# Top-2 layer in 32 full tiles of eight blocks and 7 half tiles of four blocks in place of 39 tiles of eight

**Profile.** How to read it: one execution, slowest core, us unless ns; L and a number is a source line. 1 busy time by engine, 2 the same in 40 slices (tenths; PEclk the granted TensorE clock), 3 DMA queues, 4 the chain that set the end, 5 groups by cost and what they waited for, 6 DMA issues and landing times.

```text
span 378.7 us, 11184 instructions
## 1 busy us (share of the span) xinstructions
PE 363.5 (96%) x2702; PEld 328.6 (87%) x2702; DVE 298.4 (79%) x854; ACT 244.3 (65%) x587; POOL 222.1 (59%) x593
## 2 busy tenths in 40 slices
PE   4999999999999999999999999999988999999996
PEld 3767767787999999999999999999988999997884
DVE  3799977878688888888888888888876888884443
ACT  4433324357777777777777777778676888856550
POOL 6345446767677777777777777777066552007600
PEclk9999999999999999999999999999999999999999
DMA  8999800003000000000000000000560000000212
GB/s 231 345 264 314 242 1 2 0 3 87 3 1 1 0 0 0 0 0 0 0 0 0 0 0 0 0 0 0 125 130 3 0 0 0 0 0 3 85 57 83
DMA packets 20610, 18.73 MB, mean 49 GB/s; under 512 B 4862, under 2 KB 16167, under 8 KB 20519
## 3 DMA queue, kind: packets, MB, share of 16 engines
q1 hardware_dynamic: 20416, 18.24, 17.7%
q10 hardware_dynamic: 144, 0.26, 0.2%
q0 software_dynamic: 32, 0.00, 0.0%
HBM read 15.59 MB, written 2.92 MB: 49 GB/s over the span
## 4 chain that ended last, share of the span: by engine, by line
PE 62%; issue 17%; DVE 10%; POOL 6%; DVEq 3%; ACT 1%; POOLq 0%; ACTq 0%
PE ps L1250 18%; PE ps L1240 10%; PE ps L1242 10%; PE ps L1241 10%; POOL hid_lo L418 5%; DVE hid_buf L1005 4%; DVE arena L1019 3%; PE ps L1384 2%; PE ps L1381 2%; PE ps L1341 2%; PE ps L1221 2%; DVEq L311 1%; DVE late L1013 1%; PE ps L1372 1%; PE ps L1130 1%
## 5 line engine op out<-in xcount | busy, mean ns | idle before, releaser
L1250 PE MATMUL ps<-hid_buf,slot_down 128*128 128x256 f32 x312 | 92.2, 378 | 0.0
L923 DVE TENSOR_TENSOR hid_buf<-ps,act_buf 128x256 f32<-128x256 f32 x156 | 61.5, 413 | 26.4 <-ACT act_buf L601 26.2
L418 POOL TENSOR_TENSOR hid_lo<-hid_buf,hid_hi 128x512 fp32r<-128x512 f32 x32 | 45.5, 1421 | 36.7 <-DVE hid_hi L845 36.6
L601 ACT ACTIVATE act_buf<-ps 128x256 f32<-128x256 f32 x156 | 55.2, 377 | 9.7 <-PE ps L1242 7.8
L1240 PE MATMUL ps<-x_hi,slot_hi 128*128 128x256 f32 x160 | 59.2, 370 | 0.9 <-DVE slot_lo L917 0.9
L1240 PE MATMUL ps<-x_hi,shared_hi 128*128 128x256 f32 x152 | 56.4, 371 | 0.0
L435 POOL COPY slot_x<-arena 128x32 f32 x238 | 56.0, 283 | 0.0
L933 DVE SCALAR_TENSOR_TENSOR x<-ps,w_skill,x 128x32 f32 x312 | 55.3, 234 | 0.3 <-PE ps L1250 0.3
L445 POOL TENSOR_TENSOR x_lo<-slot_x,x_hi 128x256 fp32r<-128x256 f32 x39 | 29.4, 753 | 32.1 <-ACT x_hi L576 32.1
L1250 PEld LDWEIGHTS ps<-hid_buf,slot_down 128*128 128x128 f32 x312 | 47.9, 189 | 0.2
L1242 PE MATMUL ps<-x_lo,slot_hi 128*128 128x256 f32 x160 | 44.9, 281 | 0.0
(11 more groups left out here) (193 smaller groups left out, 898.9 us busy)
## 6 DMA issues: line engine op xcount, KB each, us to landing
skill_gu<-masked_weight SPq DMA_DIRECT2D x3, 768.0 KB
arena<-in_x_dram SPq DMA_DIRECT2D x8, 256.0 KB, 5.5
skill_gu<-n_L_cond_skill_gate_dram SPq DMA_DIRECT2D x1, 2048.0 KB, 9.9
skill_gu<-in_L_cond_skill_up_dram SPq DMA_DIRECT2D x1, 2048.0 KB, 11.1
out_dram<-l_w SPq DMA_DIRECT2D x8, 256.0 KB, 2.3
arena<-in_L_cond_W_down_dram SPq DMA_DIRECT2D x1, 1024.0 KB, 15.3
masked_weight<-arena SPq DMA_DIRECT2D x1, 768.0 KB, 5.0
arena<-in_L_cond_weight_dram SPq DMA_DIRECT2D x1, 512.0 KB, 10.8
```

Of the source, the lines that this page charges most:

```text
L418: nc.gpsimd.tensor_tensor(hid_lo[:, j, :], wide_hid[:, j, :], hid_hi[:, j, :].bitcast(F32), ALU.subtract).then_inc(hid_split, 1)
L601: nc.scalar.activation(act_buf[:, q, :], ps[:, G_BANK + q, 0:UNIT], ACT.Gelu_apprx_tanh).then_inc(act_done, 1)
L923: V.tensor_tensor(hid_buf[:, q, :], ps[:, G_BANK + q, UNIT:2 * UNIT], act_buf[:, q, :], ALU.mult).then_inc(hid_ready, 1)
L1250: T.matmul(ps[:, Y_BANK + j, 0:KC], slot_dn[j][:, bass.ts(c, D)], hid_buf[:, c, :], start=c == 0, stop=c == C0 - 1).then_inc(dn_done, 1)
```

**Starting point.**

- time, median of 3 runs: 380.46 us (379.69 to 380.79)
- span of the profiled execution: 378.7 us
- TensorE matmul busy: 363.5 us, 96%
- TensorE weight load busy: 328.6 us, 87%
- VectorE busy: 298.4 us, 79%
- ScalarE busy: 244.3 us, 65%
- GpSimd busy: 222.1 us, 59%
- mean granted TensorE clock: 0.999

**Reference program.**

```python
def _gemma_mlp(x, gate_w, up_w, down_w):        # 128 -> 512 -> 128
    g = jnp.einsum('bsh,hi->bsi', x, gate_w)
    u = jnp.einsum('bsh,hi->bsi', x, up_w)
    return jnp.einsum('bsi,ih->bsh', jax.nn.gelu(g, approximate=True) * u, down_w)

rw = jax.nn.softmax(router_logits, axis=-1)     # 128 blocks x 8 experts
w, sel = jax.lax.top_k(rw, 2)
w = w / w.sum(axis=-1, keepdims=True)
dense_w = zeros((128, 8)).at[arange(128)[:, None], sel].add(w)
out = sum over experts e of dense_w[:, e] * _gemma_mlp(x, skill_gate[e], skill_up[e], skill_down[e])
out = out + _gemma_mlp(x, shared_gate, shared_up, shared_down)
x = x + out
```

**Patch.** The 256 pairs now go to 32 full tiles of eight blocks and 7 half tiles of four, 284 places instead of 312. For each expert the count is rounded up to a multiple of four; the part of it that is a multiple of eight goes to full tiles, what remains to half tiles, and what the half tiles don't hold goes to spare full tiles. VectorE works the places out with more small operations (`count_terms`, `set_positions`). The half tiles run first in the stage. Their gate, up and down products are plain fp32 matmuls of 128 columns, with no split of x or of weights: ScalarE copies the expert's gate and up weights, VectorE its down weights, and GpSimd gathers the four blocks. A half tile has two units in place of four. The preparation of full tile 0 (weights, split, rounding) moves from the shared stage into the half tiles, and four transposes of later weights (`turn_w`) move with it. The full tiles are unchanged.

```diff
@@ -48,8 +48,12 @@
     BK, BT = 8, 4
     KC, TC = BK * S, BT * S
     BX = 6
-    NK = (2 * B + E * (BK - 1)) // BK
-    NE = NK + NK % 2
+    NF = 2 * B // BK
+    NH = E - 1
+    NS = NF + NH
+    HALVES = NF * BK // BT + NH
+    assert BK == 2 * BT and 2 * B % BK == 0
+    NE = HALVES + HALVES % 2
     NT = (B + E * (BT - 1)) // BT
     TOK = B * S
     NB = B + BK
...
@@ -154,6 +163,9 @@
                                 for part, shared in (("hi", shared_hi), ("lo", shared_lo)))
             slot_dn = [layer_0.enter_context(nc.sbuf_tensor(f"slot_down{j}", [P, DN], F32)) for j in range(2)]
         slots = sb("slots", [P, max(2 * (GU + DN), 4 * L1_S)])
+        half_gu = [slots[:, 0:GU], slots[:, GU:2 * GU]] + [late[:, k * GU:(k + 1) * GU] for k in (0, 1, 0, 1, 0)]
+        half_dn = [slots[:, 2 * GU + (1 - h % 2) * DN:2 * GU + (2 - h % 2) * DN] for h in range(NH)]
+        assert NH == 7
         slot_l1 = [slots[:, q * L1_S:(q + 1) * L1_S] for q in range(4)]
         slot_x = [sb(f"slot_x{j}", [P, KC]) for j in range(2)]
         slot_x_hi, slot_x_lo = ([v[:, 0, bass.ts(j, KC)] for j in range(2)] for v in (x_hi, x_lo))
...
+            def gather_half(h):
+
+                cols = load_regs(pool, cols_of[0:1, QF + h * BT:QF + (h + 1) * BT], (NB - 1) * S)
+                if h >= GR:
+                    pool.wait_ge(gu_done, U_H + 2 * (h - GR) + 2)
+                for m in range(BT):
+                    copy = nc.gpsimd.tensor_copy(half_x[h % GR][:, bass.ts(m, S)], xT[:, bass.ds(cols[m], S)])
+                copy.then_inc(half_filled, 1)
+
             pool.wait_ge(tables_ready, 1)
             pool.wait_ge(pads_cleared, 2)
-            cols = tile_cols(pool, 0)
+            pool.wait_ge(turned, SH_T)
             for c in range(C0):
                 split_hidden((SH_T - 1) * C0 + c, c % 2)
-                if c == 0:
-                    gather_x(0, cols, range(BK // 2))
-                if c == 1:
-                    gather_x(0, cols, range(BK // 2, BK)).then_inc(x_filled, 1)
-                if c == 2:
-                    split_tile_x(0, 0)
+                if c < 2:
+                    gather_half(c)
+            gather_half(2)
+            gather_half(3)
+            gather_x(0, tile_cols(pool, 0)).then_inc(x_filled, 1)
+            for h in range(GR, NH):
+                gather_half(h)
+            split_tile_x(0, 0)
             gather_x(1, tile_cols(pool, 1)).then_inc(x_filled, 1)
             next_tile(1, 1, first=True)
-            with pool.Fori(1, (NK - 1) // 2) as i:
+            with pool.Fori(1, NF // 2 - 1) as i:
                 for j in range(2):
                     next_tile(2 * i + j, j)
-            next_tile(NK - 1, 0, gather=False)
+            next_tile(NF - 2, 0)
+            next_tile(NF - 1, 1, gather=False)
 
 
             def gather_l1(t, cols):
...
+            def fill_half(h):
+                expert, = tile_experts(act, NF + h, 1)
+                nc.scalar.activation(half_gu[h], skill_gu[:, bass.ds(expert, 1), :], ACT.Copy).then_inc(half_gu_filled, 1)
 
...
@@ -587,13 +626,11 @@
                 gelu_shared((SH_T - 1) * C0 + c, c % 2)
                 for n in range(2 * c + 1, 2 * c + 3):
                     move_w(n)
-
                 if c == 1:
                     act.wait_ge(skills_loaded, 48)
-                    expert, = tile_experts(act, 0, 1)
-                    fill_hi(0, expert)
-                if c == 2:
-                    round_tile_x(0, 0)
+                    fill_half(0)
+                if c == 3:
+                    fill_half(1)
 
 
             def gelu(u, q):
...
+            def half_tiles():
+
+                for u in range(2 * NH):
+                    gelu(U_H + u, u % 4)
+                    if u in (0, 1, 5, 7, 9):
+                        fill_half((0, 1, 5, 7, 9).index(u) + 2)
+                    if 2 <= u < 2 + N_W - 9:
+                        move_w(9 + u - 2)
+                    if u == 8:
+                        fill_hi(0, tile_experts(act, 0, 1)[0])
+                    if u == 10:
+                        round_tile_x(0, 0)
+
...
+                step(V.tensor_scalar(cnt_up, count_sb[:, 2 * E:4 * E], float(BT - 1), None, ALU.add))
+                V.tensor_scalar(cnt_full, cnt_up[:, E:2 * E], -BK, None, ALU.bitwise_and)
+                step(V.tensor_scalar(cnt_pad, cnt_up, -BT, None, ALU.bitwise_and))
+
+            pair = "p (k e) -> p k e"
+            rank, own, less_full, less_half = (sums[:, 2 * n:2 * n + 2] for n in range(4))
+            less_l1, full = sums[:, 8:9], sums[:, 9:10]
+
+            def count_terms():
+
+                both = cnt_full.unsqueeze(1).to_broadcast([P, 2, E])
+                V.tensor_tensor(cnt_half, cnt_pad[:, E:2 * E], cnt_full, ALU.subtract)
+                V.tensor_tensor(terms[:, 0:2 * E], count_sb[:, 0:2 * E], onehot, ALU.mult)
+                V.tensor_tensor(terms[:, 2 * E:4 * E].rearrange(pair, e=E), both, onehot.rearrange(pair, e=E), ALU.mult)
+                V.tensor_tensor(terms[:, 4 * E:6 * E].rearrange(pair, e=E), both, smaller.rearrange(pair, e=E), ALU.mult)
+                step(V.tensor_tensor(terms[:, 8 * E:9 * E], cnt_pad[:, 0:E], sm[0], ALU.mult))
+                V.tensor_copy(terms[:, 9 * E:10 * E], cnt_full)
+                step(V.tensor_tensor(terms[:, 6 * E:8 * E].rearrange(pair, e=E),
+                                     cnt_half.unsqueeze(1).to_broadcast([P, 2, E]), smaller.rearrange(pair, e=E), ALU.mult))
+                step(V.tensor_reduce(sums, terms.rearrange("p (n e) -> p n e", e=E), AX_X, ALU.add))
+
+            def set_positions():
+
+                V.tensor_scalar(limit, full, float(2 * B), 0.5, ALU.max, ALU.mult)
+                V.tensor_scalar(twice, less_half, 2.0, full, ALU.mult, ALU.add)
+                V.tensor_tensor(own_less, own, less_full, ALU.add)
+                V.tensor_tensor(past, rank, own, ALU.subtract)
+                V.tensor_tensor(in_full, rank, less_full, ALU.add)
+                step(V.tensor_tensor(pos[:, 2:3], rank[:, 0:1], less_l1, ALU.add))
+                step(V.scalar_tensor_tensor(base, full, 0.5, limit, ALU.mult, ALU.add))
+                step(V.scalar_tensor_tensor(moved, less_half, base, twice, ALU.add, ALU.min))
+                step(V.tensor_tensor(moved, moved, own_less, ALU.subtract))
+                step(V.scalar_tensor_tensor(moved, past, 0.0, moved, ALU.is_ge, ALU.mult))
+                step(V.tensor_tensor(pos[:, 0:2], moved, in_full, ALU.add))
+
+            iota_first = iota_q.rearrange("p (t m) -> p t m", m=BT)[:, :, 0]
...
             work_shared(2, 0, 0)
             positions()
             work_shared(2, 0, 1)
+            count_terms()
             work_shared(2, 0, 2)
+            set_positions()
             work_shared(2, 0, 3)
             places(0)
             work_shared(3, 1, 0)
...
+            def out_half(h):
+
+                cols = load_regs(dve, cols_of[0:1, NF * BK + h * BT:NF * BK + (h + 1) * BT], (NB - 1) * S)
+                dve.wait_ge(dn_done, U_H + 2 * h + 2)
+                dve.wait_ge(tile_out, T_H + h)
+                for m in range(BT):
+                    dst = x1[:, bass.ds(cols[m], S)]
+                    q = NF * BK + h * BT + m
+                    ins = V.scalar_tensor_tensor(dst, ps[:, Y_BANK + h % 2, bass.ts(m, S)], w_skill[:, q:q + 1], dst,
+                                                 ALU.mult, ALU.add)
+                ins.then_inc(tile_out, 1)
+
...
@@ -940,45 +1023,71 @@
                 if fill:
                     expert, = tile_experts(dve, t + 1, 1)
                 for c in range(C0):
-                    if first and c % 2 == 0:
-                        dve.wait_ge(hid_split, SH_T * C0 - 1 + c // 2)
+                    if first and c < 2:
+                        dve.wait_ge(dn_done, U_K - 1 + c)
                     hidden(C0 * t + (U_K + c), c)
                     if c == 0 and fill:
                         dve.wait_ge(hi_filled, t + 2)
                         split_half(1 - j, gate, expert).then_inc(gate_filled, 1)
                     if c == 1 and first:
                         split_half(1 - j, slice(I, GU), expert).then_inc(up_filled_dve, 1)
+                        out_half(NH - 1)
                     if c == 1 and not first:
                         cols = tile_cols(dve, t - 1)
                     if c >= 2 and not first:
                         out_skill(t - 1, 1 - j, cols, c - 2)
-                if first:
-                    out_shared(SH_T - 1, 1)
+
+            def fill_half_dn(h):
+
+                expert, = tile_experts(dve, NF + h, 1)
+                if h >= 2:
+                    dve.wait_ge(dn_done, U_H + 2 * h - 2)
+                V.tensor_copy(half_dn[h].rearrange("p (c d) -> p c d", d=D),
+                              skill_dn[:, bass.ds(expert * C0, C0), :]).then_inc(half_dn_filled, 1)
+
+            def half_tiles():
+
+                expert, = tile_experts(dve, 0, 1)
```

(148 more changed lines are left out.)

25 lines of the change are left out of this document (13 added, 12 removed).

**Outcome.** Faster: a run takes 2.9% less time than it did.

The changed kernel takes 370.0 us (median of 4 runs, 368.16 to 370.71) against 380.62 us for the kernel before on the same chip (4 runs, 379.69 to 381.19). The ratio is 0.971, with a 95% interval of 0.968 to 0.974: 10.6 us faster.

A forecast was written before the change was run, and what follows sets the result against it. The prediction took TensorE to bound the top-2 stage: 380.46 us less 13.9 for cheaper tiles, plus 1.5 for stalls and 1.0 for place arithmetic, gave 369.1 us, range 366.0 to 373.5.

The forecast's parts named there:

- The main mechanism: Top-2 stage: seven full tiles of 4.44 us become half tiles of 2.46 us, taking 13.9 us off TensorE's path.
- the stall expected in the half tiles: Half tiles of the top-2 stage: VectorE has less slack, with splits and register loads on top, costing TensorE 1.5 us.
- the place arithmetic: Shortly before a busy VectorE stretch: a dozen more small operations, 2 us in all, 1 us of it reaching the end.
- 2.19: VectorE's us per half tile: two products of 0.412, four adds of 0.234, one weight copy put at 0.43.
- The way that was feared most: Half tiles bound by copies, products and adds, 4.7 us each; about 383 us; slower by over 0.3% given chance 0.03.

**Why the prediction was nearly right, and which of its terms were off.**

The forecast was 369.1 us and 370.0 was measured. The main mechanism, seven cheaper TensorE slots on the path, was right. The terms around it were not: the stall expected in the half tiles didn't come, the place arithmetic cost nearly three times what was put down, and a loss in the last part was not in the sum. That the total came within 0.9 us is partly luck, since these misses nearly cancelled.

**The main cause: seven TensorE slots became cheaper.** The reasoning was that the stage is bound by TensorE, that a full tile costs 4.44 us and a half tile 2.46, and that seven times the difference, 13.9 us, lies on the path. All of it held but the sizes: a full tile costs 4.57 us and a half tile 2.68, a difference of 1.89 us and 13.2 us in all. Both sizes were counts in a window. The full tile was read from 36 products that fell into 40 us and counted as nine tiles, though tiles start 4.57 us apart; in the same window of the changed kernel 34 fell. The half tile was read from 39 matmul records in 4 us of the top-1 layer, but that view counts records which reach into the window at either end too: there as in the half tiles, 12 such records take 1.34 us from start to start. Two runs with fewer slots bear both prices out: two full tiles fewer in the kernel before took 9.5 us off it, 9.2 in the stage; two half tiles fewer in the changed kernel, with the preparation of the first full tile moved forward, took 5.0 us off the stage, 5.6 without the longer wait that this made. The stage as a whole went from 181.7 to 169.1 us.

**The wrong step: stalls in the half tiles.** 1.5 us of TensorE stall were expected there, as VectorE seemed to have little slack and two weight splits of 1.39 us each had to fit in. Instead TensorE ran without a gap until one wait of 0.45 us at the first full tile, and a wait of 0.89 us for the same kind of split, which stood ahead of the stage before, went away: a gain of 0.4 us, not a loss of 1.5. The split's price was taken from the steady loop, where GpSimd is at the other half of the weights at the same time. Before, and then in the half tiles of the changed kernel:

```profile
182.72 1.29 POOL L440 TENSOR_TENSOR slot_lo<-skill_gu,slot_hi 128x512 fp32r<-128x512 f32 x1 [0.32 <-ACT slot_hi L572]
...
183.17 1.39 DVE L917 TENSOR_TENSOR slot_lo<-skill_gu,slot_hi 128x512 fp32r<-128x512 f32 x1
```

```profile
110.57 0.89 DVE L988 TENSOR_TENSOR slot_lo<-skill_gu,slot_hi 128x512 fp32r<-128x512 f32 x1
...
113.30 0.68 DVE L988 TENSOR_TENSOR slot_lo<-skill_gu,slot_hi 128x512 fp32r<-128x512 f32 x1
```

Here GpSimd was busy only 2.52 of 12 us, and the same split took 0.89 us, a GpSimd subtraction ending 0.34 us into it, and 0.68 us with none beside it. Nor do durations of one engine add up, since they overlap. In two half tiles of the changed kernel (busy time of TensorE, its weight loads, VectorE, ScalarE and GpSimd):

```profile
104.25:109.61 5.36, 5.36 (x50) 5.36 (x49) 3.58 (x14) 4.43 (x8) 0.00 (x0) 1.00 0.00 0
```

VectorE was busy 1.79 us a tile, where 2.19 had been summed. The way that was feared most, half tiles bound by the chain of copies, products and adds at 4.7 us each, falls with the measured 2.68. The slack is not large, though: with half of the first products of the half tiles left out, 6.3 us less for TensorE, the stage became only 3.5 us shorter, and VectorE was busy 7.06 of 8 us.

**The place arithmetic cost more.** 1 us was expected of some twelve added operations at 0.16 us. Alone, put into the kernel before, that arithmetic made it 2.6 us slower (383.46 against 380.86 us), 2.8 us between the counts and the first top-2 matmul. It is cut into three stretches instead of one, and both new ones start while GpSimd subtracts; their first or second operation, of 8 or 2 elements, then takes 0.88 or 0.81 us instead of 0.15 and ends with GpSimd's. Two such holds are 1.4 us more than the count of operations tells, in a part of the kernel where VectorE has next to no slack (in the kernel before it is busy 9.86 of the 10 us from 40 to 50 us). That the holds make up most of the miss is read from the trace; no run moved the operations away from GpSimd's.

The Trainium skill, page "SBUF — State Buffer", section "Who interferes with whom", says that VectorE and GpSimd share a pair of ports which one instruction holds to its end, the other standing still meanwhile. It names VectorE instructions in a 2-port mode, which `tensor_scalar` can enter, and those with two SBUF inputs where the GpSimd instruction reads SBUF. The trace agrees: the operations held are a `TENSOR_TENSOR` on two SBUF tensors (0.88 us), a `TENSOR_SCALAR` from SBUF to SBUF (0.81 us) and the split (1.39 us against 0.68). In which mode an operation ran, the trace doesn't show; a `TENSOR_SCALAR` of a single element took 0.14 us beside the same subtraction.

**A term that was not in the sum: the last part.** It was taken to stay the same. In the two profiles of the changed kernel it took 107.2 and 106.8 us, in those of the kernel before and of five variants of the two kernels 104.6 to 105.4. TensorE waits there for the load of the masked weights, which the third layer uses, 1.7 us before, 2.7 and 2.2 us in these two, and behind the longer waits the granted clock fell from 1.00 to a mean of 0.74 and 0.57 over 4 us. With eight matmuls that nothing reads put ahead of that wait the clock stayed at 1.00, the last part took 104.6 us, and the median was 369.60 us against 370.81 for the changed kernel beside it. Against this filled kernel the lower clock cost 1.63 us in each of the two profiles, and the later end of the wait 0.9 and 0.5 us. The kernel before needed 0.7 us more than the filled one in its last part without a fall of the clock; that stays unexplained. The Trainium skill, page "TensorE: Matmul & The Clock Gate", section "What's actually happening", says that TensorE's clock is either 2.4 or 1.2 GHz, by how busy it has been; the trace agrees: in windows of half a microsecond the clock reads 1.00 before the two falls and 0.50 within them, the values between are means over these two levels, and the falls came only behind the longer idle times.

The sum of the profiles: 13.2 us from seven slots, 0.4 us from the waits, less 2.8 us for the arithmetic and 1.8 us in the last part, is 9.0 us; the changed kernel's start happened to be 0.9 us earlier, which gives the 9.8 us between the spans, to 0.1 us. Whether the change makes the long wait for the masked weights more frequent stays open. Its load is issued 0.2 us later against the stage's end, and two variants of the changed kernel with the same delay waited only 1.6 and 1.8 us; of the 20 timed runs of the kernel before 4 were some 2 us slower as well.

**What to carry to other kernels.**

Padding in the unit of work is worth its time on the engine that bounds the stage, and a second, smaller unit for the remainders can pay even in a costlier number format: a half tile in plain fp32 costs 59% of a full one, not 50%. Take the price of a slot from the distance between the starts of slots, not from a count in a window. Price an operation of VectorE by rows in which GpSimd does what it will do beside it, and where small work must go in, try to put it where GpSimd is idle, or to make one stretch of it rather than three; neither was tried here.

**What the runs showed of the hardware.**

VectorE operations of eight and of two elements took 0.88 and 0.81 us beside a GpSimd subtraction of 1.29 us and 0.15 us without one; one of a single element took 0.14 us beside it. The same 128x512 split took 1.39 us beside GpSimd and 0.68 us alone. After TensorE had been idle for 2.2 and 2.7 us, the granted clock's mean fell to 0.57 and 0.74 over 276 to 280 us, which cost 1.63 us each time, and behind idle times of 1.6 to 1.8 us in five other profiles it stayed at 1.00.
